# Projection and inversion of a delta-rule layer: one power for twelve Newton steps, a tap on ScalarE, a moved Silu, and an inversion fed in pieces

## The chip, the cores and the metric

The kernel runs on one core of one Trainium2 chip. The time is device microseconds (us) of one execution; a kernel's time is the median of its runs. A profiled execution is one more run, recorded by the hardware profiler.

The engines are named as the profile names them: PE is TensorE (PEld its weight loads), DVE is VectorE, ACT is ScalarE, POOL is GpSimd, SP is the engine that issues the transfers (DMAs) here. Each engine works through its own instructions in the order in which they are written, and waits on semaphores for the others.

## The reference, cut to what matters

Input is x of 2 sequences, 2048 positions, 128 channels. The first layer, which holds the change, is

```
h = silu(sum_i conv_w[:, i] * x shifted by i)          # 4 taps, causal
q, k, v = h @ Wq, h @ Wk, h @ Wv                       # 4 heads, q and k of 16, v of 32
q, k = l2norm(q), l2norm(k);  beta = sigmoid(h @ Wb)   # l2norm: per position and head
# per head, chunk by chunk of the sequence, with the state S:
A = tril(beta k k^T, -1)
U = solve_triangular(I + A, beta v - beta k S)
o = q S + tril(q k^T) U;   S = S + k^T U
x = layernorm(x + (rmsnorm(o) * norm_w * silu(h @ Wg)) @ Wo)
```

After it come a layer of routed experts, a linear attention and a second layer of routed experts, each with a residual and a layer norm. They are not touched.

## The kernel before

Every stage is one block of code for all engines, with a barrier of all engines between two stages. The stages that matter run in this order: `stage_project`, `stage_invert`, `stage_delta`.

**stage_project** goes over the 4096 positions in 8 groups of 512 (`GROUPS`), group g being four blocks of 128 positions. For each group, x is turned by PE (`x_up`, into `psX`), copied by ACT (`copy_x`, into `xT`), convolved by DVE (`convolve`: a first tap and three taps that add to it, into `conv`), put through Silu by ACT (into `hT`), multiplied with the weights by PE (`project`, into `psP` for k, q and beta, `psV` for v and `psG` for the gate). ACT then takes squares (`sq`), a raw copy of k and q (`kqr`), a Tanh for beta (`th`), v and the gate's Silu out of PSUM. DVE sums the squares (`normalise`, into `n2`). POOL makes the inverse roots `rn` of the 32 sums per partition by three Newton rounds of four instructions each (`newton`, L96 to L102), starting from a guess that DVE makes by integer arithmetic (L370). DVE scales k and q with them (`scale_kq`, into `kqn`, L378). PE turns the result (`kq_up`, `psE`), ACT copies it (`copy_kq`, `kqT`), PE multiplies keys with keys and queries (`scores`, `psF`, in two pairs of heads), ACT copies one half (`copy_scores`, `gk`) and DVE masks the other (`mask_scores`, L385). POOL scales and adds the halves of `gk` (`scale_rows`: `ga`, `gb`, `a`) and SP writes the sum to memory (`a_dram`).

The order of the work is written by hand: a loop of `GROUPS + 2` turns on each engine, in which turn g does the projection of group g, the turning of k and q of group g - 1, and the scores of group g - 2. The turns after the last group are called the tail below. Turns on different engines are bound to each other by semaphores alone. In the numbers of the profile "conv", "kqn" and so on leave the buffer's number out.

**stage_invert** reads `a_dram` back in one transfer with another layout (one chunk of 32 positions to a partition, `A`), rearranges it (ACT one half, DVE the other, into `A2`), makes the triangular inverses in 15 steps of two DVE instructions each (L530, L533), rearranges the result (`TT`, again a half each), writes it to `t_dram` and reads the first two pieces of that back (`inverse_in`). Beside this, for a later stage, PE turns all of x once more (`turn`, into `i_psX`), ACT copies it (`copy_x` of this stage, L505), and PE multiplies it with a matrix of 9 columns (L486) that is made from `Wo`, `norm_w` and `gate_w`; ACT copies the result out (L516).

**stage_delta** starts by loading `vk_now` and clearing four tiles, and then scans over the chunks.

Of the kernel before, what the change touches and what calls it, by code (L numbers as in the profile page):

```python
# [6 lines left out]
F32 = mybir.dt.float32  # L7
# [97 lines left out]
def stage_project(nc, io, sb):  # L105

    with ExitStack() as st:
# [11 lines left out]
        xT = tmp("xT", [D, B, KC + L])  # L119
# [15 lines left out]
        xT_ps, xT_sb, taps, conv_done, h_done = (sem(n) for n in ("xT_ps", "xT_sb", "taps", "conv_done", "h_done"))  # L135
# [3 lines left out]
        b_step, a_step, a_done, k_copied = (sem(n) for n in ("b_step", "a_step", "a_done", "k_copied"))  # L139
# [8 lines left out]
        with nc.Block(no_gpsimd_drain=True) as block:  # L148
            @block.sync
            def _(sp):  # L150
                for g in range(2):
                    sp.dma_start(x[:, blocks_of(g)], x_dram[:, g % B, g // B]).then_inc(x_in[g], 16)
                sp.dma_start(cw[:, :], io["L0_conv_w"][:, :]).then_inc(cw_in, 16)
                for n, c in (("L0_Wk", 0), ("L0_Wq", QK), ("L0_Wb", QKW), ("L0_Wv", QKW + H), ("L0_Wg", QKW + H + D)):
                    sp.dma_start(wall[:, c:c + io[n].shape[1]], io[n][:, :]).then_inc(w_in, 16)
                for g in range(2, GROUPS):
                    sp.dma_start(x[:, blocks_of(g)], x_dram[:, g % B, g // B]).then_inc(x_in[g], 16)
                for g in range(GROUPS):
                    sp.wait_ge(a_done, g + 1)
                    sp.dma_start(a_dram[:, blocks_of(g)], a16[g % 2][:, :, :, :].rearrange("p n h c -> p n (h c)")).then_inc(stored[g % 2], 16)  # L160
                for i in range(2):
                    sp.wait_ge(stored[i], 16 * GROUPS // 2)

            @block.gpsimd
            def _(pool):
# [14 lines left out]
                pool.memset(xT[:, :, 0:KC], 0.0).then_inc(const, 1)  # L180
                for i in range(2):
                    pool.memset(kqn[i][:, :, :, :, :], 0.0).then_inc(const, 1)
                made = 7
# [20 lines left out]
                for g in range(GROUPS + 2):  # L204
                    if g < GROUPS:
# [3 lines left out]
                        pool.wait_ge(guess, g + 1)  # L209
                        newton(pool, rn[:, :], nt[:, :], n2[:, :], root, NEWTON * g)  # L210
# [5 lines left out]
                        pool.wait_ge(b_step, 2 * g + 2)  # L216
                    if 1 <= g <= GROUPS:
# [6 lines left out]
            def _(pe):  # L224
# [53 lines left out]
                pe.wait_ge(const, 14)  # L278
# [18 lines left out]
            def _(act):  # L297
# [14 lines left out]

                copy_x(0)
                copy_x(1)
                for g in range(GROUPS + 2):
                    s = blocks_of(g)
                    if g < GROUPS:
                        act.wait_ge(conv_done, g + 1)
                        if g >= 2:
                            act.wait_ge(gate_ps, g - 1)  # L320
                        act.activation(hT[g % 2][:, :], conv[g % 2][:, :], ACT.Silu).then_inc(h_done, 1)
                    if g + 2 < GROUPS:
                        copy_x(g + 2)
                    if g < GROUPS:
# [10 lines left out]
                        act.activation(steps_of(vk, g)[:, :, :, 0:DV], psV[:, :, :].rearrange("p n (h c) -> p n h c", h=H), ACT.Copy).then_inc(v_done, 1)  # L335
                        act.wait_ge(gate_ps, g + 1)
                        act.activation(gateT[:, span_of(g)], psG[:, :], ACT.Silu).then_inc(gate_done, 1)
                    if 1 <= g <= GROUPS:
                        act.wait_ge(normed, g)
                        act.activation(steps_of(kq, g - 1)[:, :, :, 0:DK], kqn[(g - 1) % 2][:, :, 0, :, 0:DK], ACT.Copy).then_inc(k_copied, 1)  # L340
                        copy_kq(g - 1, 0)
                    if g >= 2:
                        copy_scores(g - 2, 0)
                    if 1 <= g <= GROUPS:
                        copy_kq(g - 1, 1)
                    if g >= 2:
# [3 lines left out]
            def _(dve):  # L350
                def convolve(g):

                    out, b, at = conv[g % 2][:, :], g % B, 512 * (g // B)
                    dve.wait_ge(xT_sb, g + 1)
                    if g >= 2:
                        dve.wait_ge(h_done, g - 1)
                    nc.vector.tensor_scalar(out, xT[:, b, at:at + 512], cw[:, 0:1], None, ALU.mult).then_inc(taps, 1)
                    for i in range(1, KC + 1):
                        dve.wait_ge(taps, KC * g + i)
# [3 lines left out]
                def normalise(g):  # L363
# [4 lines left out]
                    nc.vector.tensor_scalar(n2[:, :], n2[:, :], 1e-24, None, ALU.max).then_inc(n_step, 1)  # L368
                    dve.wait_ge(n_step, g + 1)
                    nc.vector.tensor_scalar(rn[:, :].bitcast(I32), n2[:, :].bitcast(I32), -0.5, MAGIC, ALU.mult, ALU.add).then_inc(guess, 1)  # L370

                def scale_kq(g):
                    dve.wait_ge(root, NEWTON * g + NEWTON)
                    if g >= 2:
                        dve.wait_ge(kq_ps, 2 * g - 2)
                        dve.wait_ge(k_copied, 2 * g - 2)
# [12 lines left out]
                dve.wait_ge(const, 14)  # L389
# [6 lines left out]
                for g in range(GROUPS + 2):  # L396
                    if 1 <= g <= GROUPS:
                        scale_kq(g - 1)
# [4 lines left out]
                    if g >= 2:  # L403
                        mask_scores(g - 2, 0)
                        mask_scores(g - 2, 1)
# [7 lines left out]
def stage_invert(nc, io, sb):  # L413

    SU = CH // SUB
    with ExitStack() as st:
# [3 lines left out]
        def sem(name):  # L420
            return take(nc, name)

        A, T, TT = tmp("i_A", [P, SU, SUB, H, SUB]), tmp("i_T", [P, SU, H, SUB, SUB]), tmp("i_TT", [P, SU, SUB, H, SUB])
# [3 lines left out]
        a_in, t_set, step, turned, stored = (sem(n) for n in ("a_in", "t_set", "i_step", "turned", "i_stored"))  # L427
        sb["back"] = [sem(f"i_back{i}") for i in range(4)]
        r, ident, wY = sb["r"], sb["ident"], sb["wY"]
        wo, nw, wr, centre = tmp("i_wo", [H * DV, D]), tmp("i_nw", [P, 1]), tmp("i_wr", [D, E]), tmp("i_centre", [P, P])  # L430
        w9, wnT, xT = tmp("i_w9", [D, E + 1]), tmp("i_wnT", [D, H * DV]), [tmp(f"i_xT{i}", [D, 512]) for i in range(2)]
        psA, psB, psC, psN = (st.enter_context(nc.psum_tensor(f"i_ps{n}", [P, 512], F32)) for n in "ABCN")
        psX = [st.enter_context(nc.psum_tensor(f"i_psX{i}", [P, 4, P], F32)) for i in range(2)]
        o_in, cen, nine_ps, w9_sb, wn_sb, wt_ps, wt_sb, x_ps, x_sb, n_ps = (sem(f"i_{n}") for n in (
            "o_in", "cen", "nine_ps", "w9_sb", "wn_sb", "wt_ps", "wt_sb", "x_ps", "x_sb", "n_ps"))
# [3 lines left out]
        with nc.Block(no_gpsimd_drain=True) as block:  # L439
            @block.sync  # L440
            def _(sp):
                sp.dma_start(A[:, :, :, :, :].rearrange("p s i h j -> p (s i h j)"), io["a_dram"].rearrange("(p i) c -> p (i c)", i=CH)).then_inc(a_in, 16)
                sp.dma_start(wo[:, :], io["L0_Wo"][:, :]).then_inc(o_in, 16)
                for h in range(H):
                    sp.dma_start(nw[h * DV:(h + 1) * DV, :], io["L0_norm_w"].rearrange("(n a) -> n a", a=1)).then_inc(o_in, 16)
                sp.dma_start(wr[:, :], io["L0_ffn_gate_w"][:, :]).then_inc(o_in, 16)
                sp.wait_ge(o_in, 16 * (H + 2))
# [8 lines left out]
            def _(pool):  # L456
                pool.memset(T[:, :, :, :, :], 0.0).then_inc(t_set, 1)
                pool.wait_ge(t_set, 1)
                pool.memset(T[:, :, :, :, :].rearrange("p s h i j -> p (s h) (i j)")[:, :, 0:SUB * SUB:SUB + 1], 1.0).then_inc(t_set, 1)
                pool.memset(w9[:, E:E + 1], -1.0 / D)  # L460
                pool.tensor_scalar(centre[:, :], ident[:, :], -1.0 / D, None, ALU.add).then_inc(cen, 1)

            @block.tensor
            def _(pe):
                def turn(g):
                    if g >= 2:
                        pe.wait_ge(x_sb, g - 1)
                    for k in range(4):
                        mm = nc.tensor.transpose(psX[g % 2][:, k], r[:, 4 * g + k, 0:D], ident[:, :])
                    mm.then_inc(x_ps, 1)  # L470

# [5 lines left out]
                turn(0)  # L477
                turn(1)
# [3 lines left out]
                for g in range(GROUPS):  # L482
                    pe.wait_ge(x_sb, g + 1)
                    for k in range(4):
                        at = (4 * g + k) * (E + 1)
                        mm = nc.tensor.matmul(psN[:, at:at + E + 1], xT[g % 2][:, k * P:(k + 1) * P], w9[:, :], start=True, stop=True)  # L486
                    mm.then_inc(n_ps, 1)
                    if g + 2 < GROUPS:
                        turn(g + 2)

            @block.scalar
            def _(act):
                act.wait_ge(a_in, 16)
                act.activation(A2[:, 0], by_head[0], ACT.Copy).then_inc(a_turned, 1)
# [6 lines left out]
                def copy_x(g):  # L501
                    act.wait_ge(x_ps, g + 1)
                    if g >= 2:
                        act.wait_ge(n_ps, g - 1)
                    act.activation(xT[g % 2][:, :], psX[g % 2][:, :, :].rearrange("p k l -> p (k l)"), ACT.Copy).then_inc(x_sb, 1)  # L505

                for g in range(GROUPS - 4):
                    copy_x(g)
                act.wait_ge(step, 2 * (SUB - 1))
                act.activation(TT[:, 0], T[:, 0].rearrange("p h i j -> p j h i"), ACT.Copy).then_inc(turned, 1)  # L510
                for g in range(GROUPS - 4, GROUPS):
                    copy_x(g)
                act.wait_ge(nine_ps, 2)
                act.activation(wY[:, D:LW], psC[:, 0:E + 1], ACT.Copy)
                act.wait_ge(n_ps, GROUPS)
# [1744 lines left out]
```

## Time and profile before

| | us |
|---|---|
| median of 3 runs | 823.96 (821.09 to 823.98) |
| the profiled execution, time | 822.96 |
| the profiled execution, span of its instructions | 821.2 |
| stage_project in it, up to the end of POOL's last `a` | 0 to 94.6 |
| stage_invert in it, up to the barrier | to 132.2 |

The span runs from the first to the last instruction, and all times of rows are counted from its start. Over the whole span PE is busy for 77% of the time, DVE for 51%, ACT for 43% and POOL for 38%; these are averages over stages with different limits. A row's engine is idle in front of it for the time in brackets, and the name behind the arrow is what ended that.

### The profile page before, as it was taken

How to read it: one execution, taken by the hardware profiler on the slowest of the kernel's cores; microseconds unless marked ns; L12 is line 12 of the kernel's file. 1: busy time of each engine (PE TensorE's matmuls, PEld its weight loads, DVE VectorE, ACT ScalarE, POOL GpSimd, SP SyncE). 2: the span in 40 equal slices, each digit the busy share in tenths (PEclk: the TensorE clock that was granted, in tenths of full speed). 3: DMA queues.
4: the chain of work that ended last, by engine and by line, in shares of the span. 5: the costliest groups of instructions: out<-in, count | busy, mean ns of one | idle time of the engine just before them, and what ended most of it. 6: DMA issues, size and time to landing. Idle time of an engine off the chain costs nothing. (4 is left out here: it accounts for less than half of the span.)

```text
span 821.2 us, 40428 instructions
## 1 busy us (share of the span) xinstructions
PE 630.7 (77%) x16731; PEld 470.9 (57%) x16731; DVE 415.6 (51%) x1442; ACT 355.2 (43%) x943; POOL 311.5 (38%) x577
## 2 busy tenths in 40 slices
PE   5776367899998835999748888886149988989883
PEld 4565266888888823999736666665114444444442
DVE  3664180133332664455614454646684666566654
ACT  4565131122223731687724444543014555555552
POOL 3577401122211553344153335424322344544424
PEclk9799555699998865999959999997558999999997
DMA  4000202222223936565321001100333323233330
GB/s 112 2 20 17 76 0 105 70 88 96 89 93 127 283 70 145 158 200 188 102 67 29 26 26 29 29 26 2 61 68 92 90 86 99 89 88 94 92 88 12
DMA packets 70740, 66.47 MB, mean 81 GB/s; under 512 B 17071, under 2 KB 60254, under 8 KB 70400
## 3 DMA queue, kind: packets, MB, share of 16 engines
q1 hardware_dynamic: 65376, 55.43, 22.0%
q0 software_dynamic: 5280, 10.00, 5.8%
q8 instruction: 43, 0.70, 0.4%
q14 instruction: 41, 0.34, 0.1%
HBM read 20.70 MB, written 11.93 MB: 40 GB/s over the span
## 5 line engine op out<-in xcount | busy, mean ns | idle before, releaser
L1977 PE MATMUL e_psH<-wac,e_xT 128*64 x184 | 91.4, 620 | 5.0 <-DVE e_up_w L2182 2.5
L1979 PE MATMUL e_psH<-e_up_w,e_xT 128*64 128x512 f32 x184 | 91.5, 621 | 0.0
L1924 POOL DMA_INDIRECT e_row<-xe_dram,e_read_at x46 | 44.7, 972 | 91.2 <-DVE spare L2165 65.3
L1929 POOL DMA_INDIRECT out<-spare,e_write_at x46 | 46.7, 1015 | 48.2 <-ACT spare L2054 37.8
L1998 PE MATMUL e_psY<-vb,e_hT 128*64 x368 | 49.9, 279 | 14.8 <-issue 13.4
L1109 POOL DMA_INDIRECT e_row<-xe_dram,e_read_at x39 | 37.1, 950 | 52.9 <-DVE spare L1273 35.9
L611 POOL TENSOR_TENSOR tb<-tinv,mb 128x128 f32<-128x128 f32 x64 | 24.3, 403 | 82.4 <-PE d_psY L625 82.4
L1998 PEld LDWEIGHTS e_psY<-vb,e_hT 128*64 128x64 f32 x368 | 38.9, 136 | 23.9 <-issue 23.9
L1195 ACT ACTIVATE e_hT<-mid_ps,e_b 128x128 f32<-128x128 f32 x156 | 44.8, 378 | 14.1 <-PE mid_ps L1151 11.3
L2001 PE MATMUL e_psY<-e_down_w,e_hT 128*64 128x128 f32 x368 | 50.0, 279 | 0.0
L2158 DVE TENSOR_TENSOR e_h<-e_pre,e_psH 128x512 f32<-128x512 f32 x46 | 31.6, 687 | 32.6 <-ACT e_pre L2043 15.2
L1977 PEld LDWEIGHTS e_psH<-wac,e_xT 128*64 128x64 f32 x184 | 22.0, 139 | 39.4 <-issue 36.6
L1151 PE MATMUL mid_ps<-e_xT,e_up_w 128*128 128x128 f32 x312 | 43.7, 285 | 0.2 <-issue 0.2
L736 DVE TENSOR_TENSOR S<-d_psS,on 128x64 f32<-128x64 f32 x64 | 14.3, 223 | 57.3 <-PE d_psS L682 57.3
L2031 ACT ACTIVATE e_up_w<-wac 128x512 f32 x46 | 28.9, 627 | 32.8 <-DVE e_words L2152 26.9
L1159 PE MATMUL mid_ps<-wb,e_hT 128*128 x312 | 41.6, 277 | 0.4 <-issue 0.2
L1988 PEld LDWEIGHTS e_psT<-ident,e_h 128*128 128x128 f32 x184 | 19.3, 141 | 38.0 <-issue 28.4
L1677 DVE TENSOR_TENSOR a_sc<-mid_ps,a_tri 128x512 f32<-128x512 f32 x64 | 40.9, 679 | 0.0
L1151 PEld LDWEIGHTS mid_ps<-e_xT,e_up_w 128*128 128x128 f32 x312 | 39.5, 199 | 0.4 <-issue 0.4
L2043 ACT ACTIVATE e_pre<-e_psH 128x512 f32<-128x512 f32 x46 | 27.4, 597 | 27.1 <-PE e_psH L1979 19.8
L2001 PEld LDWEIGHTS e_psY<-e_down_w,e_hT 128*64 128x64 f32 x368 | 38.9, 136 | 0.0
L1159 PEld LDWEIGHTS mid_ps<-wb,e_hT 128*128 128x128 f32 x312 | 37.9, 192 | 1.1 <-issue 0.8
(390 smaller groups left out, 1807.6 us busy)
## 6 DMA issues: line engine op xcount, KB each, us to landing
e_down_w<-vb SPq DMA_DIRECT2D x92, 128.0 KB
e_up_w<-wa SPq DMA_DIRECT2D x39, 256.0 KB
xe_dram<-xe SPq DMA_DIRECT2D x2, 2080.0 KB, 14.3
vk_now<-vk SPq DMA_DIRECT2D x18, 192.0 KB
kq_now<-kq SPq DMA_DIRECT2D x18, 192.0 KB, 2.2
gk_now<-gk SPq DMA_DIRECT2D x18, 128.0 KB, 2.0
outs_dram<-spare SPq DMA_DIRECT2D x9, 256.0 KB
r<-in_L_attn_hidden_states SPq DMA_DIRECT2D x8, 256.0 KB, 4.5
```

Of the source, the lines that this page charges most:

```text
L1109: pool.indirect_dma_start(out=row[g % ROWS][:, :], out_offset=None, in_=x_dram, in_offset=bass.IndirectOffsetOnAxis(ap=read_at[:, g:g + 1] ...
L1151: mm = nc.tensor.matmul(psH[g % 2][:, f], up_w[g % DEEP][:, f * P:(f + 1) * P], xT[g % 2][:, :], start=True, stop=True)
L1159: mm = nc.tensor.matmul(psY[g % 2][:, 0:D], hT[g % DEEP][:, f], wb[:, bass.ds(who * NF + f, 1)].rearrange("p a d -> p (a d)"), start=(f == ...
L1195: act.activation(hT[g % DEEP][:, f], psH[g % 2][:, f], ACT.Gelu, bias=b1[:, bass.ds(who * NF + f, 1)]).then_inc(h_done, 1)
L1677: ins = v.tensor_tensor(sc[:, g].rearrange("p k h l -> p (k h) l"), psS[g][:, :].rearrange("p (a l) -> p a l", l=HALF_T), tri[:, :].unsque ...
L1924: pool.indirect_dma_start(out=row[g % ROWS][:, :], out_offset=None, in_=x_dram, in_offset=bass.IndirectOffsetOnAxis(ap=read_at[:, g:g + 1] ...
L1929: pool.indirect_dma_start(out=out, out_offset=bass.IndirectOffsetOnAxis(ap=write_at[:, g:g + 1], axis=0), in_=z[:, g], in_offset=None, bou ...
L1977: nc.tensor.matmul(psH[g % 2][0:HALF, j], xT[g % 2][:, 0:HALF], wac[:, bass.ds(who[0][j], 1)].rearrange("p a f -> p (a f)"), start=True, s ...
L1979: mm = nc.tensor.matmul(psH[g % 2][HALF:P, j], xT[g % 2][:, HALF:P], up_w[g % 2][j][:, :], start=True, stop=True)
L1998: nc.tensor.matmul(psY[0:HALF, j], hT[g % 2][:, j, k * P:k * P + HALF], wb[:, bass.ds(who[0][j] * NF + k, 1)].rearrange("p a d -> p (a d)" ...
L2001: mm = nc.tensor.matmul(psY[HALF:P, j], hT[g % 2][:, j, k * P + HALF:(k + 1) * P], down_w[g % DEEP][:, j, k], start=(k == 0), stop=(k == N ...
L2158: v.tensor_tensor(h[g % 2][:, :, :], pre[g % 2][:, :, :], psH[g % 2][:, :, F:2 * F], ALU.mult).then_inc(h_done, 1)
```

## The change

In `stage_project`:

- POOL makes the inverse roots with one instruction, `n2` to the power -0.5 (a tile of constants, `nt`), in place of the guess on DVE and the twelve Newton instructions; it now stands behind `beta` and `mb`.
- The first tap of the convolution goes from DVE to ACT (`first_tap`, a Copy with a scale per channel), two groups ahead.
- ACT's order within a turn changes: the Silu of the convolution of group g + 1 (`silu_h`) stands in the middle of turn g, where it stood at the head of turn g + 1, and the first `copy_kq` goes ahead of the gate's Silu.
- PE's order: `project` ahead of `x_up`.
- DVE's order: `scale_kq` of group g goes from the head of turn g + 1 into turn g, between the two calls of `mask_scores`.
- SP loads the small weights of the next stage, and after each write of a piece to `a_dram` waits for it and reads that piece back in the inversion's layout.

In `stage_invert`: the one big read and the reads of weights are gone; POOL makes what PE waits for first; `turn` and `copy_x` are gone, since PE takes the rows that the convolution left in `xT` (which now lies in `spare` and lives on); ACT's last work in the stage is its half of `TT`.

```
                     for g in range(GROUPS):
+                    n = blocks_of(g)
                     sp.wait_ge(a_done, g + 1)
-                    sp.dma_start(a_dram[:, blocks_of(g)], a16[g % 2][:, :, :, :].rearrange("p n h c -> p n (h c)")).then_inc(stored[g % 2], 16)
-                for i in range(2):
-                    sp.wait_ge(stored[i], 16 * GROUPS // 2)
+                    sp.dma_start(a_dram[:, n], a16[g % 2][:, :, :, :].rearrange("p n h c -> p n (h c)")).then_inc(stored[g % 2], 16)
+                    sp.wait_ge(stored[g % 2], 16 * (g // 2 + 1))
+                    sp.dma_start(A[n.start * NC:n.stop * NC, :, :, :, :].rearrange("p s i h j -> p (s i h j)"),
+                                 io["a_dram"].rearrange("(p i) c -> p (i c)", i=CH)[n.start * NC:n.stop * NC]).then_inc(a_in, 16)
...
-                        pool.wait_ge(guess, g + 1)
-                        newton(pool, rn[:, :], nt[:, :], n2[:, :], root, NEWTON * g)
                         pool.wait_ge(masks, 3)
...
                         pool.wait_ge(b_step, 2 * g + 2)
+                        pool.wait_ge(guess, g + 1)
+                        pool.tensor_tensor(rn[:, :], n2[:, :], nt[:, :], ALU.pow).then_inc(root, 1)
...
                 for g in range(GROUPS + 2):
+                    if g < GROUPS:
+                        project(g)
                     if g + 2 < GROUPS:
                         x_up(g + 2)
-                    if g < GROUPS:
-                        project(g)
...
+                def first_tap(g):
+
+                    act.wait_ge(xT_sb, g + 1)
+                    if g >= 2:
+                        act.wait_ge(h_done, g - 1)
+                    act.activation(conv[g % 2][:, :], xT[:, g % B, 512 * (g // B):512 * (g // B) + 512], ACT.Copy, scale=cw[:, 0:1]).then_inc(tapped, 1)
...
                 copy_x(0)
+                act.wait_ge(cw_in, 16)
+                first_tap(0)
                 copy_x(1)
+                first_tap(1)
+                silu_h(0)
...
-                    dve.wait_ge(xT_sb, g + 1)
-                    if g >= 2:
-                        dve.wait_ge(h_done, g - 1)
-                    nc.vector.tensor_scalar(out, xT[:, b, at:at + 512], cw[:, 0:1], None, ALU.mult).then_inc(taps, 1)
+                    dve.wait_ge(tapped, g + 1)
...
                 for g in range(GROUPS + 2):
-                    if 1 <= g <= GROUPS:
-                        scale_kq(g - 1)
                     if g + 1 < GROUPS:
                         convolve(g + 1)
                     if g < GROUPS:
                         normalise(g)
                     if g >= 2:
                         mask_scores(g - 2, 0)
+                    if g < GROUPS:
+                        scale_kq(g)
+                    if g >= 2:
                         mask_scores(g - 2, 1)
```

How the orders move is shown by the rows of a turn in the middle of `stage_project`. In the rows an engine's instruction stands with the semaphores that it waits for. On DVE before, the turn begins with the scaling of the group ahead, which waits for POOL's `root`:

```order
L378 TENSOR_TENSOR kqn<-kqr,rn 128x32x16 [waits k_copied,raw,kq_ps,root]
L357 TENSOR_SCALAR conv<-xT,cw 128x512 [waits h_done,xT_sb]
L360 SCALAR_TENSOR_TENSOR conv<-xT,cw,conv 128x512 [waits taps] x3
L366 TENSOR_REDUCE n<-sq 128x32 [waits squared]
L368 TENSOR_SCALAR n<-n 128x32 [waits sums]
L370 TENSOR_SCALAR rn<-n 128x32 [waits n_step]
L385 TENSOR_TENSOR kq<-psF,cau 128x4x32 [waits g_sb]
```

On DVE with the change, the same turn (`spare` is where the turned rows now lie):

```order
L380 SCALAR_TENSOR_TENSOR conv<-spare,cw,conv 128x512 [waits tapped]
L380 SCALAR_TENSOR_TENSOR conv<-spare,cw,conv 128x512 [waits taps] x2
L386 TENSOR_REDUCE n<-sq 128x32 [waits squared]
L390 TENSOR_SCALAR n<-n 128x32 [waits root,sums]
L406 TENSOR_TENSOR kq<-psF,cau 128x4x32 [waits g_sb]
L406 TENSOR_TENSOR kq<-psF,cau 128x4x32
L399 TENSOR_TENSOR kqn<-kqr,rn 128x32x16 [waits k_saved,k_copied,raw,kq_ps,root]
L406 TENSOR_TENSOR kq<-psF,cau 128x4x32 [waits g_sb]
```

The scaling has moved from ahead of the taps to behind the sums and the first pair's mask of the same turn.

On ACT before, from the gate's Silu (`spare<-psG`) to the squares of the next turn:

```order
L337 ACTIVATE spare<-psG 128x512 [waits gate_ps]
L340 ACTIVATE kq<-kqn 128x4x4x16 [waits normed]
L306 ACTIVATE kqT<-psE 128x512 [waits kq_ps]
L310 ACTIVATE gk<-psF 128x4x64 [waits f_ps]
L306 ACTIVATE kqT<-psE 128x512 [waits kq_ps]
L310 ACTIVATE gk<-psF 128x4x64 [waits f_ps]
L321 ACTIVATE hT<-conv 128x512 [waits gate_ps,conv_done]
L300 ACTIVATE xT<-psX 128x512 [waits xT_ps]
L328 ACTIVATE sq<-psP 128x512 [waits sums,proj]
```

On ACT with the change, from the first copy of turned k and q to the squares of the next turn:

```order
L313 ACTIVATE kqT<-psE 128x512 [waits kq_ps]
L356 ACTIVATE spare<-psG 128x512 [waits gate_ps]
L307 ACTIVATE spare<-psX 128x512 [waits xT_ps]
L324 ACTIVATE hT<-conv 128x512 [waits gate_ps,conv_done]
L317 ACTIVATE gk<-psF 128x4x64 [waits f_ps]
L313 ACTIVATE kqT<-psE 128x512 [waits kq_ps]
L365 ACTIVATE kq<-kqn 128x4x4x16
L331 ACTIVATE conv<-spare,cw 128x512 [waits h_done,xT_sb]
L317 ACTIVATE gk<-psF 128x4x64 [waits f_ps]
L344 ACTIVATE sq<-psP 128x512 [waits sums,proj]
```

The Silu (`hT`) now stands ahead of both copies of scores (`gk`), and the tap (`conv<-spare`) is new.

In the inversion ACT's rows before are these (`i_A` stands for both `A` and its rearranged copy):

```order
L494 ACTIVATE i_A<-i_A 128x1024 [waits a_in]
L496 ACTIVATE wY<-i_wo,i_nw 128x128 [waits i_o_in]
L498 ACTIVATE i_w<-i_psA 128x8 [waits i_nine_ps]
L500 ACTIVATE i_wnT<-i_psB 128x128 [waits i_wt_ps]
L505 ACTIVATE i_xT<-i_psX 128x512 [waits i_x_ps] x2
L505 ACTIVATE i_xT<-i_psX 128x512 [waits i_n_ps,i_x_ps] x2
L510 ACTIVATE i_TT<-i_T 128x1024 [waits i_step]
L505 ACTIVATE i_xT<-i_psX 128x512 [waits i_n_ps,i_x_ps] x4
L514 ACTIVATE wY<-i_psC 128x9 [waits i_nine_ps]
L516 ACTIVATE r<-i_psN 128x32x9 [waits i_n_ps]
```

and with the change:

```order
L495 ACTIVATE wY<-i_wo,i_nw 128x128 [waits i_o_in]
L497 ACTIVATE i_w<-i_psA 128x8 [waits i_nine_ps]
L499 ACTIVATE i_wnT<-i_psB 128x128 [waits i_wt_ps]
L501 ACTIVATE i_A<-i_A 128x1024 [waits a_in]
L503 ACTIVATE wY<-i_psC 128x9 [waits i_nine_ps]
L505 ACTIVATE r<-i_psN 128x32x9 [waits i_n_ps]
L507 ACTIVATE i_TT<-i_T 128x1024 [waits i_step]
```

Eight copies are gone, and nothing stands behind `i_TT`.

## Rows read from the trace of the kernel before

**Rows 1.** Windows, 15 to 76 us: PE, PEld, DVE, ACT, POOL busy; clock; DMA

```profile
15.00:76.00 61.00, 46.11 (x836) 35.48 (x836) 36.27 (x72) 33.46 (x76) 40.11 (x116) 0.86 0.05 11
```

**Rows 2.** Timeline, one loop of DVE and POOL: start, duration, instruction, idle before

```profile
46.95 0.71 DVE L378 TENSOR_TENSOR kqn<-kqr,rn 128x512 f32<-128x512 f32 x1 [1.08 <-POOL rn L102]
...
48.23 3.17 DVE L360 SCALAR_TENSOR_TENSOR conv<-xT,cw,conv 128x512 f32<-128x512 f32 x3
...
52.51 0.24 POOL L96 TENSOR_TENSOR nt<-rn 128x32 f32<-128x32 f32 x1 [1.05 <-DVE rn L370]
...
56.34 0.71 DVE L378 TENSOR_TENSOR kqn<-kqr,rn 128x512 f32<-128x512 f32 x1 [1.58 <-POOL rn L102]
```

**Rows 3.** Timeline, the pieces of a turn on PE, ACT and DVE

```profile
45.38 0.49 DVE L385 TENSOR_TENSOR kq<-psF,cau 128x128 f32<-128x128 f32 x2 [1.45 <-ACT gk L310]
...
45.92 0.49 PE L243 MATMUL psP<-wall,hT 128*128 128x132 f32 x2 [0.41 <-ACT hT L321]
...
47.81 1.02 PE L250 MATMUL psG<-hT,wall 128*128 128x512 f32 x2
...
48.01 0.60 ACT L328 ACTIVATE sq<-psP 128x512 f32<-128x512 f32 x1 [1.66 <-PE psV L245]
...
48.67 0.60 PE L259 MATMUL psE<-ident,kqn 128*128 128x128 f32 x4
...
49.20 0.85 PE L273 MATMUL psF<-kqT 16*32 16x64 f32 x64
...
49.53 0.63 ACT L337 ACTIVATE spare<-psG 128x512 f32<-128x512 f32 x1
...
50.31 0.63 ACT L306 ACTIVATE kqT<-psE 128x512 f32<-128x512 f32 x1
50.79 0.43 ACT L310 ACTIVATE gk<-psF 128x256 f32<-128x256 f32 x1
```

**Rows 4.** Timeline, a projection that ran at the lower clock

```profile
36.34 0.81 PE L243 MATMUL psP<-wall,hT 128*128 128x132 f32 x2
...
40.21 0.60 ACT L328 ACTIVATE sq<-psP 128x512 f32<-128x512 f32 x1 [3.18 <-PE psV L245]
```

**Rows 5.** Timeline, the first two turns on ACT

```profile
9.09 1.28 ACT L321 ACT_TABLE_LOAD   x1
...
14.94 0.60 ACT L328 ACTIVATE sq<-psP 128x512 f32<-128x512 f32 x1 [3.44 <-PE psV L245]
...
19.91 0.60 ACT L328 ACTIVATE sq<-psP 128x512 f32<-128x512 f32 x1 [1.66 <-PE psV L245]
```

**Rows 6.** Timeline, the tail of the projection

```profile
88.56 1.17 PE L273 MATMUL psF<-kqT 16*32 16x64 f32 x64 [1.09 <-DVE kq L385]
...
90.81 1.18 PE L273 MATMUL psF<-kqT 16*32 16x64 f32 x64 [1.09 <-DVE kq L385]
...
93.92 0.72 POOL L201 TENSOR_TENSOR a<-ga,gb 128x256 f32<-128x256 f32 x1
```

**Rows 7.** Timeline, from the barrier to the first step of the inversion

```profile
97.16 1.80 POOL L457 MEMSET i_T<- 128x2048 f32 x1 [2.52 <-POOLq L148]
...
99.26 0.56 POOL L461 TENSOR_SCALAR i_centre<-ident 128x128 f32<-128x128 f32 x1
102.07 1.06 ACT L494 ACTIVATE i_A<-i_A 128x1024 f32<-128x1024 f32 x1 [9.65 <-DMA i_A<-a_dram]
...
103.16 0.35 DVE L530 TENSOR_TENSOR i_prod<-i_A,i_T 128x120 f32<-128x120 f32 x1 [0.39 <-ACT i_A L494]
...
104.32 0.28 ACT L500 ACTIVATE i_wnT<-i_psB 128x128 f32<-128x128 f32 x1
```

**Rows 8.** Timeline, the end of the inversion and the barrier behind it

```profile
126.81 0.89 SPq L410 DMA_DIRECT2D tinv<-t_dram  x2
...
131.44 0.43 ACT L516 ACTIVATE r<-i_psN 128x288 f32<-128x288 f32 x1 [2.55 <-PE i_psN L486]
132.18 0.53 SPq L585 DMA_DIRECT2D vk_now<-vk  x1
```

More of the change, by code:

```diff
@@ L118, in stage_project @@
         mask_s, eye, ones_h = sb["mask_s"], sb["eye"], sb["ones_h"]
-        xT = tmp("xT", [D, B, KC + L])
+        xT, A, wo, nw, wr, a_in, o_in = (sb[n] for n in ("xT", "i_A", "wo", "nw", "wr", "a_in", "o_in"))
         conv, hT = [tmp(f"conv{i}", [D, 512]) for i in range(2)], [tmp(f"hT{i}", [D, 512]) for i in range(2)]
@@ L335, in _ @@
                         act.activation(steps_of(vk, g)[:, :, :, 0:DV], psV[:, :, :].rearrange("p n (h c) -> p n h c", h=H), ACT.Copy).then_inc(v_done, 1)
+                    if 1 <= g <= GROUPS:
+                        copy_kq(g - 1, 0)
+                    if g < GROUPS:
                         act.wait_ge(gate_ps, g + 1)
                         act.activation(gateT[:, span_of(g)], psG[:, :], ACT.Silu).then_inc(gate_done, 1)
-                    if 1 <= g <= GROUPS:
-                        act.wait_ge(normed, g)
-                        act.activation(steps_of(kq, g - 1)[:, :, :, 0:DK], kqn[(g - 1) % 2][:, :, 0, :, 0:DK], ACT.Copy).then_inc(k_copied, 1)
-                        copy_kq(g - 1, 0)
+                    if g + 2 < GROUPS:
+                        copy_x(g + 2)
+                    if g + 1 < GROUPS:
+                        silu_h(g + 1)
                     if g >= 2:
@@ L345, in _ @@
                         copy_kq(g - 1, 1)
+                        act.activation(steps_of(kq, g - 1)[:, :, :, 0:DK], kqn[(g - 1) % 2][:, :, 0, :, 0:DK], ACT.Copy).then_inc(k_saved, 1)
+                    if g + 2 < GROUPS:
+                        first_tap(g + 2)
                     if g >= 2:
@@ L456, in _ @@
             def _(pool):
+                pool.memset(w9[:, E:E + 1], -1.0 / D)
+                pool.tensor_scalar(centre[:, :], ident[:, :], -1.0 / D, None, ALU.add).then_inc(cen, 1)
                 pool.memset(T[:, :, :, :, :], 0.0).then_inc(t_set, 1)
@@ L481, in _ @@
                 nc.tensor.matmul(psC[:, 0:E + 1], wnT[:, :], w9[:, :], start=True, stop=True).then_inc(nine_ps, 1)
[L482 to L489, printed above, removed]
+                for n in range(BLOCKS):
+                    mm = nc.tensor.matmul(psN[:, n * (E + 1):(n + 1) * (E + 1)], xT[:, n // PER, KC + n % PER * P:KC + n % PER * P + P], w9[:, :],
+                                          start=True, stop=True)
+                mm.then_inc(n_ps, 1)
             @block.scalar
             def _(act):
-                act.wait_ge(a_in, 16)
-                act.activation(A2[:, 0], by_head[0], ACT.Copy).then_inc(a_turned, 1)
                 act.wait_ge(o_in, 16 * (H + 2))
@@ L2226, in build @@
             sb["mask_s"], sb["eye"] = step("mask_s", [P, 2]), step("eye", [P, CH])
+            sb["i_A"], sb["a_in"] = step("i_A", [P, CH // SUB, SUB, H, SUB]), take(nc, "a_in")
+            sb["wo"], sb["nw"], sb["wr"], sb["o_in"] = step("i_wo", [H * DV, D]), step("i_nw", [P, 1]), step("i_wr", [D, E]), take(nc, "i_o_in")
             stage_project(nc, io, sb)
```

100 lines of the change are left out of this document (40 added, 60 removed).

## The prediction, as it was put on record

> **What bounds the kernel now.** I read the windows of the projection first, then the timeline of one of its turns, then the two ends of the inversion. Over the turns no engine is full: of 61 us PE is busy for 46, POOL for 40, DVE for 36, ACT for 33 [rows 1]. So it is a loop of waits, and the timeline shows which one: the scaling of k and q (`kqn`) comes round every 56.34 - 46.95 = 9.39 us, and both times DVE stood idle for it until POOL's last Newton step [rows 2]. Between the two lie, end to end, the scaling (0.71), the four taps (the last three until 51.40), the sums and the guess (1.1), and twelve POOL instructions of about 0.24 with their waits, from 52.51 to 56.34: 3.83. DVE's scaling waits for POOL, POOL's guess waits for DVE, and the next taps are queued behind the scaling. PE and ACT only follow.
>
> In the inversion two stretches are idle for the thirty DVE steps: from the end of the projection's last `a` (93.92 + 0.72 = 94.64) [rows 6] to the first step at 103.16 [rows 7], and from the last read's issue (127.70) to the start of the next stage at 132.18, where ACT still copies out `r` until 131.87 [rows 8].
>
> **The turn.** Without the Newton steps, and with `scale_kq` behind the sums, that loop is cut. I lay the new order out from the pieces of a turn [rows 3], counted from the start of `sq`. PE: the gate's pass starts 0.20 before it and holds PE for 0.86 (47.81 to 48.67), then `x_up` and `kq_up`, four transposes of one shape, 0.53 each (48.67 to 49.20); so the first `kq_up` starts at 1.19 and ends, 0.60 long, at 1.79. ACT is free at 1.52 (48.01 to 49.53) and so waits a little: `copy_kq` at 1.82, then steps of 0.48 (50.31 to 50.79) for the gate's Silu, `copy_x`, `silu_h` and the first `gk`, which starts at 3.74 and ends at 4.17. DVE masks (0.49) until 4.7, PE starts the second pair of scores at 4.85 and ends them (0.85) at 5.70; the next `project` stands behind them and takes 2.09 (45.92 to 48.01). **A turn is 7.8 us**, held by PE and ACT in turn, against 9.39.
>
> What is hidden in it: DVE's taps follow the last mask of the turn before (5.70 + 0.43 + 0.49 - 7.8, that is at -1.2), take at most the 3.17 of [rows 2] and end at 2.0, before `silu_h` wants them at 3.26; sums and maximum end at about 3.1; the first tap on ACT costs one step of 0.48 where ACT waits for the second pair of scores anyway. If that cover went, it would cost its 0.48 a turn.
>
> **The power.** No row of before shows one. Its floor is one POOL instruction on 32 numbers, 0.24, and its nearest dear row is what it replaces, 3.83 [rows 2]. It can begin at 3.1 and DVE wants it at 4.7, after the mask, so all up to 1.5 is free; I take a price within that, nearer to the one instruction that it is. At 3.83 POOL itself would set the turn: its loop now is 9.39 less the 1.05 it idles, less 3.83, so 4.5 without Newton, 8.35 with a power of 3.83, which is 0.5 more in each of six turns and about 2.5 in the tail: 5.5 us less gain.
>
> **The start.** The first tap of group 1 goes in between ACT's copy and the load of the activation table, 0.55; the load is 1.28 long and Silu follows it [rows 5]. `sq` of group 0 moves from 14.94 to 15.5. The Trainium skill ("ScalarE: Activation LUTs", section "What ACT_TABLE_LOAD costs") counts a drain of 1.38 with each switch beside the load; the trace has only the 1.28, and by the page the start would be 1.4 later and the time 811 in place of 810. Turn 0 takes the 4.97 between the first two `sq` [rows 5] plus 0.9, since `copy_x` with its wait for the transposes comes ahead of the Silu: 5.85. Turn 1 has no scores yet: 1.82 + 3 x 0.48, the Silu's own 0.62, and 2.1 with the handover to PE: 6.05.
>
> **The sum of the projection.** Turns 2 to 5 at 7.8, turn 6 without `x_up` and `copy_x` at 7.0: `sq` of group 7 is at 15.5 + 5.85 + 6.05 + 31.2 + 7.0 = 65.6. In the tail a pair of scores follows the other every 2.25 (88.56 to 90.81) and from the start of the last to the end of the last `a` it is 3.83 (90.81 to 94.64) [rows 6]. The first pair of group 6 can start 5.6 after that `sq` (scores of group 5, their copy and mask twice, with `kq_up` of group 7 between), so the tail is 5.6 + 3 x 2.25 + 3.83 = 16.2, and the last `a` ends at 81.8, not 94.64: 12.85 saved.
>
> **The clock.** This used the higher of the clock's two levels (2.4 GHz; the mean of the turns is 0.86 of it [rows 1]). A projection at the lower one (1.2 GHz) took 40.21 - 36.34 = 3.87 in place of 2.09 [rows 4]; of the seven after the first, three began or ran so. Before, that was hidden in DVE's loop; now `project` is in the loop, and each such turn costs 1.8 and some of the gate's pass, 2.0. Bounds are none of them and all six turns; I take three again: 6.0. That leaves **6.85** for the projection.
>
> **The inversion.** At its head the big read is gone, and the barrier is later by one more issue on SP, some 0.4 (0.89 for two [rows 8]). It came 97.16 - 94.64 = 2.52 after the last `a` [rows 6, 7], so now 2.9. Behind it POOL makes `w9` and `centre` (0.75), then `T` (1.80 and 0.3): 2.85. ACT's chain is longer: those 0.75, PE's small products with ACT's small copies (at most 1.5, from the end of `i_A` at 103.13 to 104.60), its half of `A` (1.06): 3.3 [rows 7]. The read of the last piece starts when its write has landed, at most 2.5 after `a`. No row shows such a read; the big one, eight times the size, took 4.9 (97.16 to 102.07), and the write of a piece no more than 2.5, which I take: it is in at 5.0, in time. At 4.9 the whole gain here would be gone. First step at 2.9 + 3.3 = 6.2 after the last `a`, against 8.5: **2.3** saved. At the end nothing is behind the second issue of `tinv` at 127.70; the barrier took 0.31 (131.87 to 132.18), so the next stage starts at 128.0 for 132.18: 4.2, of which I count **4.1**; its first load is issued behind `tinv` and PE waits for that one either way [rows 8]. PE's 32 products now run beside DVE's steps; only if they outlasted those would `TT` be late.
>
> **Sum.** 6.85 + 2.3 + 4.1 = 13.25. The profiled execution took 822.96, its span and 1.8 around it, so 809.7; the median of the runs is 1.0 higher. I forecast **810**.
>
> **Rivals.**
> 1. *The clock stays high.* With the gaps in PE's turn down from about three to one (from 3.3 to 4.85) it may never fall after the start: 6.0 more, 803.7. Against it: that gap and the small products of scores on each side of it come in every turn.
> 2. *The turn hardly shortens*, since some wait that I took as hidden ends last (taps beside POOL's `scale_rows`, a power near 3.83, handovers): the turns keep 9 and more, the tail gains 2, the inversion 6.4, so about 814 to 818.
> 3. *The clock stays low*: PE is now in the loop. A turn would be 1.8 longer in `project`, 1.6 in the pieces ahead of `copy_kq` (1.79 doubled) and 0.3 in the scores (0.85 to 1.17), 11.5 in all; six such turns cost 22, and the kernel takes 825; beyond five it is slower than before. Against it: long rows of PE work before ended in the higher level each time. The Trainium skill ("TensorE: Matmul & The Clock Gate", section "What's actually happening") calls the low level the default that activity releases, and the rows agree in that the first projection is the slow one [rows 5].
> 4. *The other side: a dear power.* If POOL computes it number by number, its loop is 4.5 + p; six turns and the tail lose the whole 13.25 at 6 x (4.5 + p - 8.6) + p = 13.25, so p = 5.4. At 10 us the time is about 842. For it: nothing in the trace bounds p from above.
>
> **How the numbers follow.** Forecast 0.50 (806 to 813), rival 1 0.15, rival 2 0.22, rival 3 0.06, rival 4 0.07. The range 802 to 818 holds the forecast, nearly all of rival 1 and most of rival 2. Under 0.5%, 4 us, no change can be told here. Faster by more is the first three and a little of the others, 0.89; within, 0.04, from rival 3 and a power near 5; slower 0.07.
>
> **What would show it.** Right: `kqn` without an idle wait for POOL, a turn from `sq` to `sq` of 7.8 at the high clock and near 10 where `project` is at the low one; last `a` near 88; first step 6 us later; the next stage's first load right behind `tinv`. Wrong: a power over 1.5 us, DVE waiting for it; ACT's `hT` waiting for taps; or PE at half clock through the turns.

## The result, and the profile after

The changed kernel took 835.84 us (median of 10 runs, 830.40 to 837.45) against 823.93 for the kernel before (10 runs, 820.86 to 827.11). The ratio is 1.0144 with a 95% interval of 1.0118 to 1.0171: **slower by 1.4%**, where 810 and faster was forecast. The profiled execution took 834.88 us (its span is 833.2), which is 25.2 over the 809.7 of the prediction's sum.

Where it went is read in four places. First, one turn of the loop that [rows 2] showed, in the timeline of DVE after the change (start, duration, instruction, idle before):

```profile
42.13 0.85 DVE L399 TENSOR_TENSOR kqn<-kqr,rn 128x512 f32<-128x512 f32 x1 [4.96 <-POOL rn L223]
42.91 0.47 DVE L406 TENSOR_TENSOR kq<-psF,cau 128x128 f32<-128x128 f32 x2
43.31 2.91 DVE L380 SCALAR_TENSOR_TENSOR conv<-spare,cw,conv 128x512 f32<-128x512 f32 x3
46.15 0.67 DVE L386 TENSOR_REDUCE n<-sq 128x32 f32<-128x512 f32 x1
46.85 0.18 DVE L390 TENSOR_SCALAR n<-n 128x32 f32<-128x32 f32 x1
...
52.65 0.86 DVE L399 TENSOR_TENSOR kqn<-kqr,rn 128x512 f32<-128x512 f32 x1 [4.97 <-POOL rn L223]
```

and in that of POOL over the same stretch:

```profile
42.05 0.40 POOL L226 COPY vk<-kqn 128x256 f32<-128x256 f32 x1
...
47.18 5.44 POOL L223 TENSOR_TENSOR rn<-n,nt 128x32 f32<-128x32 f32 x1 [0.51 <-DVE n L390]
52.57 0.40 POOL L226 COPY vk<-kqn 128x256 f32<-128x256 f32 x1
```

The power takes 5.44 us for 32 numbers a partition; the twelve small instructions that it replaced took 3.83 with their waits [rows 2]. DVE waits for it 4.96 us in the turn, and the scaling comes round after 52.65 - 42.13 = 10.52 us, here and in the three turns that follow, against 9.39 before. The loop is still closed, in a new order: scaling, mask, taps, sums on DVE (5.05), then the power on POOL (5.44). POOL itself waits for only 0.51 of the turn.

Second, the tail and the head of the inversion, from the timeline of all engines:

```profile
87.75 5.44 POOL L223 TENSOR_TENSOR rn<-n,nt 128x32 f32<-128x32 f32 x1
...
94.14 1.12 PE L266 MATMUL psE<-ident,kqn 128*128 128x128 f32 x4 [5.39 <-DVE kqn L399]
...
105.06 0.72 POOL L208 TENSOR_TENSOR a<-ga,gb 128x256 f32<-128x256 f32 x1
...
109.16 1.80 POOL L473 MEMSET i_T<- 128x2048 f32 x1
...
110.48 1.06 ACT L501 ACTIVATE i_A<-i_A 128x1024 f32<-128x1024 f32 x1
...
111.87 0.35 DVE L521 TENSOR_TENSOR i_prod<-i_A,i_T 128x120 f32<-128x120 f32 x1 [0.36 <-POOL i_T L475]
```

The last power stands bare on the path (PE idles 5.39 for it), and the last `a` ends at 105.78, 11.14 later than before [rows 6]. From there to the first step it is 6.09 us (8.52 before; 6.2 was predicted).

Third, the end of the inversion:

```profile
124.88 0.43 ACT L505 ACTIVATE r<-i_psN 128x288 f32<-128x288 f32 x1 [13.27 <-PE i_psN L488]
...
134.98 0.88 SPq L432 DMA_DIRECT2D tinv<-t_dram  x2
136.33 0.53 SPq L576 DMA_DIRECT2D vk_now<-vk  x1
```

`r` is out long before, and the next stage starts 0.47 us behind the second `tinv`. From the first step to the next stage it took 24.46 us, and 29.02 before [rows 7, 8]: 4.56 less (4.1 was predicted). So the next stage starts at 136.33 instead of 132.18, only 4.15 later.

Fourth, **the stages behind, in which nothing was edited**: from that start to the end of the span they took 696.8 us, and 689.1 before. About two thirds of the loss lies there. In `stage_delta` the step of PE's loop grew from 6.33 to 6.48 us (means of the last eleven steps) at the same granted clock (1.00). At the loop's head stand 32 products, which the trace shows as 64 passes (a product of these f32 tiles is two passes, each with a weight load). In the timeline of PE, first of the kernel before, then after, the instruction behind them starts 0.78, and 0.95, after the first pass:

```profile
182.95 0.88 PE L625 MATMUL d_psY<-vk_now,tb 32*32 32x48 f32 x64 [0.45 <-DVE uw L759]
183.73 0.33 PE L682 MATMUL d_psS<-S,mt 16*32 16x32 f32 x16
```

```profile
186.66 1.06 PE L616 MATMUL d_psY<-vk_now,tb 32*32 32x48 f32 x64 [0.46 <-DVE uw L750]
187.61 0.33 PE L673 MATMUL d_psS<-S,mt 16*32 16x32 f32 x16
```

And in the linear attention (from the start of the first `a_sc` to that of the last it takes 140.6 us, 138.0 before), after the change, timeline of PE:

```profile
449.48 1.13 PE L1563 MATMUL mid_ps<-a_sc,a_vm 64*32 64x64 f32 x93 [0.40 <-DVE a_sc L1668]
452.82 0.54 PE L1563 MATMUL mid_ps<-a_sc,a_vm 64*32 64x64 f32 x35 [2.22 <-issue]
...
577.48 1.88 PE L1563 MATMUL mid_ps<-a_sc,a_vm 64*32 64x64 f32 x114 [1.27 <-DVE a_sc L1668]
581.12 0.46 PE L1563 MATMUL mid_ps<-a_sc,a_vm 64*32 64x64 f32 x14 [1.76 <-issue]
```

Twice PE stops in the middle of a run of 128 passes, in the second and in the last of the attention's sixteen runs, and waits for nothing that the profile shows ("issue"). Before, both runs go through in one. The second of them there:

```profile
442.81 1.47 PE L1572 MATMUL mid_ps<-a_sc,a_vm 64*32 64x64 f32 x128 [0.40 <-DVE a_sc L1677]
```

### The profile page after: what moved, and what is told of

Its sections match the earlier page's. It is cut to its first block and busy times, and to the rows that moved or that the text cites. A ratio compares the mean times of both kernels' runs of the same rounds, so it can differ in the third digit from the quotient of the medians.

```text
span 833.2 us, 40268 instructions
## 1 busy us (share of the span) xinstructions
PE 633.4 (76%) x16699; PEld 472.8 (57%) x16699; DVE 409.9 (49%) x1426; ACT 355.9 (43%) x943; POOL 332.7 (40%) x490
## 5 line engine op out<-in xcount | busy, mean ns | idle before, releaser
L602 POOL TENSOR_TENSOR tb<-tinv,mb 128x128 f32<-128x128 f32 x64 | 24.3, 402 | 83.3 <-PE d_psY L616 83.3
L223 POOL TENSOR_TENSOR rn<-n,nt 128x32 f32<-128x32 f32 x8 | 43.5, 5440 | 7.7 <-DVE n L390 7.5
```

Of the source, the lines that this page charges most:

```text
L223: pool.tensor_tensor(rn[:, :], n2[:, :], nt[:, :], ALU.pow).then_inc(root, 1)
```

## The experiments

Two questions: what the power costs, and why stages that nobody touched became slower. Times are medians beside runs of the kernel before on the same chip.

### The parts apart

Newton's steps back in the changed kernel (**e1**), the power alone in the kernel before (**e2**), the inversion part alone (**e3**: the second list of the change, and what SP and the layout need for it), and only the layout (**e4**: `xT` in `spare` and the moved tiles, no instruction changed). The edit of e1 and, turned round, of e2:

```
-                        pool.tensor_tensor(rn[:, :], n2[:, :], nt[:, :], ALU.pow).then_inc(root, 1)
+                        newton(pool, rn[:, :], nt[:, :], n2[:, :], root, NEWTON * g)
...
+                    nc.vector.tensor_scalar(rn[:, :].bitcast(I32), n2[:, :].bitcast(I32), -0.5, MAGIC, ALU.mult, ALU.add).then_inc(guess, 1)
```

> All of the change but the power: POOL makes the roots with the twelve Newton instructions and DVE makes the guess, in the new orders. Theory 1 (the power of 5.44 us stands in a loop with DVE: scaling, mask, taps, sums, power): the loop falls from 10.5 to about 9.1 us, the last a ends near 94, the next stage starts near 125, and the time is about 815.5 if the stages behind it take the 689 us they took before. Rival (the new orders of ACT, PE and DVE are slow in themselves): turns stay near 10.5 and the time near 835. If the stages behind keep the 697 us that they took in the changed kernel, theory 1 gives about 823.

> The kernel before with only the power in place of guess and Newton, on the same spot of POOL's order; nothing else changes. Theory 1: the loop of 9.39 loses 3.83 and the guess of 0.2 and gains 5.47, so about 10.8 a turn, eight turns, and the time is about 835. If the power also slows what comes after the projection, 843. Rival (orders are to blame, not the power): near 824.

> The kernel before with only the part on the inversion: its matrix read in pieces, the weights loaded early, no second turning of x, the turned rows kept in spare. The projection keeps its old orders and Newton. Theory 1: 2.4 us less to the first step and 4.6 less to the next stage, 817 if the stages behind take what they took before. Layout theory (the stages behind are some 7.7 us longer in the changed kernel because tiles lie elsewhere): 824.6.

> The kernel before with every tile where the changed kernel has it (the turned rows in spare, spare 8 numbers longer, room for the inversion's early tiles) and no instruction changed. Layout theory: the stages behind the inversion take some 7.7 us more, 831.6. Theory 1 and the theory that the stages behind depend on when they start: the same as before, 824.

| | median | ratio to before | last `a` starts | next stage starts |
|---|---|---|---|---|
| before | 826.61 | | 93.9 | 132.2 |
| e1 | 825.18 | 0.9973 (0.9949 to 0.9997) | 94.0 | 125.3 |
| e2 | 835.47 | 1.0116 (1.0076 to 1.0156) | 105.4 | 143.7 |
| e3 | 827.52 | 1.0017 (0.9992 to 1.0042) | 94.1 | 125.4 |
| e4 | 827.12 | 1.0005 (0.9980 to 1.0030) | 93.9 | 132.2 |

The power alone brings its whole 11.5 us in the projection (the medians show 8.9 of them). With Newton's steps kept, all the rest of the new order in the projection saves nothing there (94.0 for 93.9). The inversion part saves its 6.8 to 6.9 us, and the kernel is no faster for it: in e1 and e3 the delta step is 6.48 and 6.46 us and PE's "issue" idle in the attention's `a_sc` products 6.2 and 6.3 us (the change 5.9, before 1.9, e2 and e4 2.0). So neither the power nor the layout slows the later stages; the inversion part does. (The 1.9 to 2.0 of the others are short gaps in the eighth and the twelfth run, which every kernel here has.)

### Where the loops stand

The inversion part takes 32 transposes out of PE's program. What stands behind them in the program moves: the loop of `stage_delta`, and the attention with its own loop (its second to fifteenth run). Both are real loops on PE with a jump back. The fill puts dead transposes of the identity behind the last product of the inversion, where PE is idle (in e6 at the start of the stage behind `stage_delta`):

```
                 mm.then_inc(n_ps, 1)
+                for k in range(32):
+                    nc.tensor.transpose(psA[:, 0:P], ident[:, :], ident[:, :])
```

> The inversion part alone, with 32 dead transposes of the identity on TensorE behind the last product of the inversion, where TensorE is idle; they put back the number of TensorE instructions that the removed transposes took, so both TensorE loops behind stand at the same place in its program as before. Place theory (a loop of TensorE issues slower at the place that the change gave it): the step of the delta stage returns from 6.5 to 6.33 us and its first 64 products from 0.94 to 0.77 us; the delta stage takes about 126 instead of 128.1 us, the attention loop about 138 instead of 141.5, and the whole comes to about 820 us (7 us under before, ratio about 0.992). Rival (what costs later is that the stages start sooner, or that TensorE's clock is another): step stays 6.5 us, time about 827 (ratio 1.00).

> The inversion part alone, with the same 32 dead transposes put behind the delta stage's loop, at the start of TensorE's program of the next stage. Place theory: delta step stays 6.5 us (its loop still stands 64 slots earlier than before), the attention loop, which stands behind them, goes back to about 138 us; the whole lies between, about 823 to 824. Rival (it is the amount of TensorE work or the start of the stages that counts): both loops behave alike, either both as before or both as in the inversion part alone.

> The inversion part alone, with 16 dead transposes behind the last product of the inversion: both loops stand half way (32 slots instead of 64 earlier than before). Place theory: the step of the delta stage need not be half way, 6.33 or 6.5 or something else by where the loop's head falls, but it is the same in every turn; whole between 819 and 828. Rival (start time, clock): step 6.5, about 827.

> The whole change with the guess and Newton's steps in place of the power, and 32 dead transposes behind the last product of the inversion. Place theory: delta step 6.33 us, next stage still starting near 125.3, the whole near 818 to 820 (ratio about 0.99 to 0.992), under both kernels. Rival: step 6.5, about 825 (0.997).

> The whole change as it is, with 32 dead transposes behind the last product of the inversion. Place theory: the delta step is 6.33 us, the next stage starts at 136.3 as in the change itself, and the whole comes to about 828 us (7 to 8 under the change, ratio to before about 1.005). Rival (the stages behind are slower with the change for another reason): delta step 6.5, whole about 835 (1.014).

> The kernel before with 32 dead transposes more behind the last product of the inversion: both TensorE loops stand 64 slots later in its program than before. Place theory: the step of the delta stage is the same in every turn, 6.33 or 6.5 or another by where the loop falls, and the 64 products at the loop's head differ if it does; the whole moves by what both loops do (817 to 831). Rival (only fewer instructions, an earlier start or an idle TensorE ahead makes the loops slower): step 6.33 and whole as before, 824.

| | median | ratio to before | delta step | "issue" idle in the `a_sc` products |
|---|---|---|---|---|
| e5, e3 with 32 | 818.40 | 0.9934 (0.9913 to 0.9956) | 6.34 | 2.1 |
| e6, e3 with 32 behind the first loop | 820.65 | 0.9944 (0.9921 to 0.9966) | 6.46 | 1.9 |
| e7, e3 with 16 | 821.58 | 0.9965 (0.9942 to 0.9989) | 6.33 | 4.9 |
| e8, e1 with 32 | 815.64 | 0.9901 (0.9864 to 0.9938) | 6.32 | 2.3 |
| e10, the change with 32 | 830.99 | 1.0042 (1.0015 to 1.0068) | 6.33 | 2.1 |
| e12, before with 32 | 834.58 | 1.0077 (1.0045 to 1.0109) | 6.33 | 2.1 |

The place decides. Work that is added makes three kernels faster by 0.7 to 1.0 points, and e6 mends the attention, which stands behind its fill, and leaves the loop ahead of it as slow as it was. The half fill of e7 mends the delta loop and leaves the attention with two pauses: 0.97 us between two passes in the second run (2.46 in e3) and 2.65 in the last (2.29). e8 beats both kernels. e12 was badly placed: PE ends the inversion of the kernel before, so the transposes lie on the path, as its timeline shows, and the next stage starts 5.9 us later; both its loops run as before.

```profile
131.09 6.63 PE L491 MATMUL i_psA<-ident 128*128 128x128 f32 x32
...
138.09 0.53 SPq L587 DMA_DIRECT2D vk_now<-vk  x1
```

That left how the place acts. In the DMA view of the kernel before, one queue carries instructions, in packets of 16 KB (packets, MB, share). PE's records of that run are 35,140, waits and branches among them. A turn of the delta loop has 1,043 and one of the attention's loop 496; with seventeen turns of the one and thirteen of the other left out as repeats, 10,961 remain. That is 255 to a packet, so a packet of 256 instructions fits:

```profile
q8 instruction: 43, 0.70, 0.4%
```

In the changed kernel such a packet starts at 450.5 in the first pause above, and one lies at the start of the second (578.4, 1.39 long). Two fills test it (**e13**: 4 transposes; **e14**: 128 of 32 by 32).

> The inversion part alone with 4 dead transposes behind the last product of the inversion. In the inversion part alone TensorE pauses for 0.18 us in every turn of the delta loop behind pass 11 of the 64 that head it, and twice in the attention's products, for 2.47 us behind pass 94 of 128 and for 2.29 us behind pass 115, while one of its own instruction packets of 16 KB lands. Block theory (TensorE pauses at fixed places of its instruction stream, the ends of blocks of 256 instructions; a transpose is two instructions, weights and pass): all three pauses come 4 passes earlier, behind pass 7, 90 and 111, equally long; step 6.5 us, the whole near 827. Rival (the pauses belong to these products or to what runs beside them): they stay at 11, 94 and 115, or are gone.

> The inversion part alone with 128 small dead transposes (32 by 32) behind the last product of the inversion, 256 instructions, where 32 transposes mended it. Block theory: the loops stand one whole block later and so as badly as without: pauses behind pass 11, 94 and 115 again, delta step 6.5 us, the whole near 827 (ratio 1.002, if the 128 transposes stay hidden behind the inversion's last steps). Rival (the slow loops come from the missing instructions or from the idle TensorE, and more of them mend it): step 6.33, the whole near 818 to 820 (0.993).

The first pause in the attention, timeline of PE in e3, e13 and e14:

```profile
439.71 1.14 PE L1547 MATMUL mid_ps<-a_sc,a_vm 64*32 64x64 f32 x94 [0.40 <-DVE a_sc L1652]
443.05 0.54 PE L1547 MATMUL mid_ps<-a_sc,a_vm 64*32 64x64 f32 x34 [2.20 <-issue]
```

```profile
441.32 1.11 PE L1549 MATMUL mid_ps<-a_sc,a_vm 64*32 64x64 f32 x90 [0.40 <-DVE a_sc L1654]
444.67 0.64 PE L1549 MATMUL mid_ps<-a_sc,a_vm 64*32 64x64 f32 x38 [2.23 <-issue]
```

```profile
442.90 1.14 PE L1549 MATMUL mid_ps<-a_sc,a_vm 64*32 64x64 f32 x94 [0.40 <-DVE a_sc L1654]
446.79 0.54 PE L1549 MATMUL mid_ps<-a_sc,a_vm 64*32 64x64 f32 x34 [2.75 <-issue]
```

Four transposes, eight instructions, move it by four passes from 94 to 90, and 256 instructions put it back at 94. The second pause went from 115 to 111 in e13; in e14 it is there at 115 with 0.40 us only, while the first run has a new one of 0.94 at pass 86, 511 instructions ahead of the other. The one in the delta loop, by the starts of the weight loads, stood behind pass 11, 7 and 11 of the 64 (0.18, 0.21 and 0.18 us). The three belong to one grid: in e3 PE runs 4,095 instructions from the pause in the last turn of the delta loop to the first in the attention, 16 x 256 less one, and 516 from the same pass in the last turn of the attention's loop to the second pause, about 2 x 256. e13 took 826.95 (one run), e14 826.21, ratio 1.0021 (1.0000 to 1.0043), delta step 6.49 and 6.46. A fill of 128 mends nothing, where one of 32 mends all: PE pauses at ends of blocks of 256 instructions of its own program.

A long pause seems to cost more than its length. Behind each first pause of over 2 us (the change, e1, e3, e11, e13, e14) the granted clock falls from 1.00 to 0.50, the lower level, for 3 to 7 us, in the change from 453.3 to 456.7; in the other kernels it stays at 1.00 there. From the first `a_sc` to the last it is 140.6 to 143.4 us in the six, and 135.9 to 139.9 in the others.

### The price of the power

In **e9** (`rn[:, 0:8]` for `rn[:, :]`, with the fill) the power covers a quarter of the numbers, and the kernel leaves out the roots of the other columns, which hold a constant 0.25; in **e11** it is taken in two.

> The whole change, but the power is taken of 8 of the 32 columns only (the other three quarters of the inverse roots are left out and stand at a constant, so what is normalised with them is not what is asked), with 32 dead transposes behind the last product of the inversion. If the power costs by the number (5.44 us for 32 columns) it takes 1.36 us, within the bound that the prediction set, and nothing else is wrong with the prediction but the place of the loops: the turn comes to about 7.8 us, the last a begins near 88, the next stage near 119.6, the whole near 810 (804 to 815; ratio 0.983). Rival (the price of the power is mostly one of the instruction): power about 4 to 5.4 us, turn 9 to 10.5, whole 820 to 828. Rival (turn is held by another engine, as the prediction's second way has it): power 1.36 us, turn still 9.2 to 9.6, whole about 816.

> The whole change with the power taken in two instructions, of columns 0 to 7 and of 8 to 31. Price by the number: 1.36 and 4.08 us, in sum 5.4, turn as in the change. Price of the instruction: both take more than their share, sum up to 10.9 us, and every turn is longer by what the sum gains.

The instructions that write `rn` in e11, and that in e9 (least, median, most of the durations in ns):

```profile
L223 POOL TENSOR_TENSOR rn<-n,nt x8: 1637/1649/1683, 17.6 to 90.0; 128x8 f32<-128x8 f32 x8
L224 POOL TENSOR_TENSOR rn<-n,nt x8: 4159/4164/4167, 19.2 to 91.6; 128x24 f32<-128x24 f32 x8
```

```profile
L224 POOL TENSOR_TENSOR rn<-n,nt x8: 1635/1647/1679, 17.8 to 71.8; 128x8 f32<-128x8 f32 x8
```

1.65 for 8 columns, 4.16 for 24, 5.44 for 32: 0.16 us a column and 0.4 for the instruction. e11 took 840.47 (one run; its two parts are 0.37 longer than one). e9 took 811.69 against 826.88, ratio **0.9804 (0.9769 to 0.9838)**: its last `a` begins at 86.1 and ends at 86.82, its next stage starts at 117.4, the last `sq` is at 69.83 (with the clock's 6.0, the prediction had 71.6). In its turns the scaling follows the mask without a wait for POOL, as the timeline of DVE shows:

```profile
48.23 0.49 DVE L407 TENSOR_TENSOR kq<-psF,cau 128x128 f32<-128x128 f32 x2 [3.08 <-ACT gk L318]
48.64 0.68 DVE L400 TENSOR_TENSOR kqn<-kqr,rn 128x512 f32<-128x512 f32 x1
```

With a power of 1.65, 0.15 over the bound that the prediction set, and PE's loops back in place, the time comes to 0.9804 x 823.93 = 808 for the 810 forecast.

## Why the prediction was wrong, point by point

- **The power** is the step that failed: "all up to 1.5 is free; I take a price within that, nearer to the one instruction that it is". It measures 5.44. The trace had no row of a power, and the row taken for its floor (0.24, a product) is another kind of work; both bounds were rows of other operations, and neither bounds it from above. With 1.65 (e9) the same orders end the last `a` at 86.82, with 5.44 at 105.78.
- **"That loop is cut"** was wrong at any price. `scale_kq` only changed sides: the scaling still waits for POOL with the next taps queued behind it, and the loop is 5.05 and the power long. By that sum, an estimate, it stays under the predicted turn of 7.8 as long as the power is under about 2.7, so e9 does not feel it. With 5.44 the four longest turns are 10.52, where rival 4 counted POOL's work alone, 4.5 + 5.44 = 9.94. Rival 4 was the right one, at a chance of 0.07; by its own sum it gave no more than a draw at 5.4, and at 10 us that sum gives about 855, not the 842 that it states.
- Together these put the last `a` at 105.78, where the prediction's sum has 94.64 - 6.85 = 87.79: 18.0 of the 25.2 us.
- **The stages behind** were taken to cost what they did before, which the prediction did not even say. They took about 7.8 us more. `stage_delta` is 1.5 of that: fourteen steps at 0.16 more, against 1.0 less in its first three. The two pauses in the attention are 2.47 and 2.17 between two passes. Most of the rest, 1.4, lies in the first layer of routed experts, which takes 83.3 us in the profile before, 84.7 after and up to 86.3 in the runs above; no run ties that to the change.
- **The head of the inversion** held in its number, 2.43 saved for the 2.3 said, partly by luck: what ended last was not ACT's chain but POOL's second clearing of `T` (the row of 111.87 waits for it), 0.74 long where 0.3 was taken. **Its end** held, 4.56 and 4.1, and so did **the start**: the first `sq` is at 15.83, said was 15.5. The Trainium skill ("ScalarE: Activation LUTs", section "What ACT_TABLE_LOAD costs") would have put a drain of 1.38 beside the load; the trace has the load at 9.92, 1.28 long, right behind the tap and with `hT` at 11.22 right behind it, so no drain shows there.
- **Turn and clock** could only be judged in e9. From `sq` to `sq` its third turn, at a granted clock of 1.00, took 7.63 us, where 7.8 was said; the four behind it took 8.15 to 9.43 at 0.95 to 0.68, so some projections still ran at the lower of the clock's two levels (1.2 GHz), as had been assumed.
- e1 shows what rival 2 names: with Newton's 3.83 the new order gains nothing in the projection (and not the 2 in the tail that rival 2 still had).

## What to carry to other kernels

An operation of which the trace has no row is unbounded from above; measure it alone, in the smallest kernel that has it, before it goes into a loop. Moving a wait past the work behind it does not open a loop as long as the next round's input stands behind the same wait. When an edit changes how many instructions an engine has ahead of a loop or a long run of small products, time what stands behind it again: here that took back all that the inversion part had won, and 32 instructions of no use brought most of it home.

## What the runs showed that was not expected

- GpSimd's power costs 0.16 us for each column of 128 numbers (5.44 us for 128x32), where a product of the same shape takes 0.24.
- TensorE stops at certain ends of blocks of 256 of its instructions: mostly 1.8 to 2.8 us idle in straight products, and about 0.2 us a turn in the products behind a jump back. The Trainium skill ("Runtime: NRT & Kernel Launch", section "Instruction fetch mechanics") says that instructions come in blocks of 16 KiB, 256 of them, and that a crossing is mostly hidden. The size agrees with the packets (43 with 0.70 MB), with the 4,095 instructions between two pauses and with e14; hidden these crossings were not.
- Not every end of a block costs: in the attention the pauses were mostly long at pass 90 to 115, with 0.40 us at 115 in e14; they took 0.97 us between two passes at 78 (e7) and 0.60 at 62 in e8, and at 62 in e5 there was none. What decides that stays open, and so does the pause in the delta loop, beside which no instruction packet lands.
